# GNN and attention-MoE kernel: first stage reordered around the first row block, score products between projections, first rows of a chunk in mid-chunk

### Which function is being tuned?

```python
x = x + gnn(_layernorm(x), adj, adj, ...)          # x: 2048 x 256, adj: 2048 x 2048
x = x + ffn(_layernorm(x)[None], ...)[0]

def gnn(x, adj_a, adj_b, W_sa, a_sa, W_gcnb, b_gcnb, Wa, ba, Wb, bb):
    attn_a = sigmoid(concatenate([adj_a @ x, x], axis=1) @ Wa.T + ba)
    attn_b = sigmoid(concatenate([adj_b @ x, x], axis=1) @ Wb.T + bb)
    h = x @ W_sa
    scores = (h @ a_sa[0, :256])[:, None] + (h @ a_sa[0, 256:])[None, :]
    e = where(adj_a != 0, exp(-leaky_relu(scores, 0.01)), 0.0)
    x_a = (e / (sum(e, axis=1, keepdims=True) + 1e-05)) @ h
    x_b = adj_b @ (x @ W_gcnb) + b_gcnb
    return sigmoid(attn_a * x_a + attn_b * x_b)

# ffn: layernorm, attention of 8 heads, residual, layernorm,
#      mixture of 8 experts (top 2, capacity 410), residual
```

### Which lines change?

On SyncE's queue W_sa and a_sa come right behind the first block of x; W_gcnb gets its own semaphore, and the ten small gate and bias loads are issued by ScalarE. VectorE normalises the first block, sums the attention rows and splits the weights before it turns to the second block; statistics and rows of blocks 1 to 3 are spread between projections. TensorE turns blocks 1 to 3 after projections 2, 5 and 8 and makes the four left-score products after projections 9 and 11, in banks 0 and 1. The first exponentials, masks and halves stand among the last four projections. In the second stage the Z rows of a chunk are made two chunks later in steps 5 and 6 (before: one chunk later in step 15), NB rows in steps 9 and 10, and the Z rows of the last two chunks after it.

```diff
--- before.py
+++ after.py
@@ -141,7 +141,7 @@
         wsl_bc = W[:, 0, 0:KT * P].rearrange("p (k n) -> p k n", k=KT)
         a_bc = W[:, 1, :]
 
-        WG16 = scratch[:, 2048:2048 + KT * (WA + WB)].bitcast(F16).rearrange("p (s k n) -> p s k n", s=2, k=KT)
+        WG16 = scratch[:, 4352:4352 + KT * (WA + WB)].bitcast(F16).rearrange("p (s k n) -> p s k n", s=2, k=KT)
         wsl16 = scratch[:, 3584:3584 + KT * P].bitcast(F16).rearrange("p (s k n) -> p s k n", s=2, k=KT)
         p_sum = scratch[:, 0:2048].rearrange("p (b n) -> p b n", b=2)
         r_den = scratch[:, 4096:4352]
@@ -181,7 +181,7 @@
 
         x_in = [sem(f"x_in{i}") for i in range(4)]
         adj_in = [sem(f"adj_in{i}") for i in range(2 * QUAD)]
-        gnn_w_in, block_w_in, bias_in, experts_b_in = sem("gnn_w_in"), sem("block_w_in"), sem("bias_in"), sem("experts_b_in")
+        gnn_w_in, gnn_g_in, block_w_in, bias_in, experts_b_in = sem("gnn_w_in"), sem("gnn_g_in"), sem("block_w_in"), sem("bias_in"), sem("experts_b_in")
         moe_zeroed = sem("moe_zeroed")
         const_made = sem("const_made")
         pool_step = sem("pool_step")
@@ -365,6 +365,7 @@
         LAST = STEPS * UNITS
 
         H_BANK, G_BANK = (2, 3, 6), (4, 5, 7)
+        Z_TURNS, SL_AFTER = (2, 5, 8), (9, 11)
 
 
         QK_JOBS = [(1, 0, 0), (0, 0, 0), (1, 1, 0), (1, 0, 1), (1, 0, 2), (1, 0, 3)]
@@ -433,18 +434,10 @@
                     sp.dma_start(X[:, 4 * i:4 * i + 4, :], xv[:, 4 * i:4 * i + 4, :]).then_inc(x_in[i], 16)
 
                 load_x(0)
+                sp.dma_start(WG[:, :, 0:D], W_sa.rearrange("(k p) d -> p k d", p=P)).then_inc(gnn_w_in, 16)
+                sp.dma_start(a_bc, a_sa.to_broadcast((P, 2 * D))).then_inc(gnn_w_in, 16)
                 load_x(1)
-                sp.dma_start(WG[:, :, 0:D], W_sa.rearrange("(k p) d -> p k d", p=P)).then_inc(gnn_w_in, 16)
-                sp.dma_start(WG[:, :, WA:WA + D], W_gcnb.rearrange("(k p) d -> p k d", p=P)).then_inc(gnn_w_in, 16)
-                for w, at in ((Wa, 0), (Wb, 1)):
-                    wv_ = w.rearrange("o (s k p) -> p (o s) k", s=2, p=P)
-                    for s in range(2):
-                        for k in range(KT):
-                            c = WA + D + 2 * s + at
-                            sp.dma_start(WG[:, k, c:c + 1], wv_[:, s, k:k + 1]).then_inc(gnn_w_in, 16)
-                sp.dma_start(a_bc, a_sa.to_broadcast((P, 2 * D))).then_inc(gnn_w_in, 16)
-                sp.dma_start(gate_b[:, 0:1], ba.rearrange("(o d) -> o d", o=1).to_broadcast((P, 1))).then_inc(gnn_w_in, 16)
-                sp.dma_start(gate_b[:, 1:2], bb.rearrange("(o d) -> o d", o=1).to_broadcast((P, 1))).then_inc(gnn_w_in, 16)
+                sp.dma_start(WG[:, :, WA:WA + D], W_gcnb.rearrange("(k p) d -> p k d", p=P)).then_inc(gnn_g_in, 16)
                 load_x(2)
                 load_x(3)
 
@@ -758,26 +751,28 @@
                                      start=(n == 0 and k == 0), stop=(n == 2 and k == KT - 1))
                 ins.then_inc(proj_done, 1)
 
-            turn_rows(Z, 0, 0)
-            turn_rows(Z, 0, 1)
-            pe.wait_ge(wg_hi, 2)
-            pe.wait_ge(wg_lo, 2)
-            for c in range(4):
-                for t in range(4 * c, 4 * c + 4):
-                    project(t)
-                if c + 2 < 4:
-                    turn_rows(Z, 0, c + 2)
-
-            pe.wait_ge(proj_act, 2 * (T - 1))
-            pe.wait_ge(proj_dve, T - 1)
-            for c in range(4):
+            def make_sl(c):
+
+                pe.wait_ge(turned_kept, 8)
+                pe.wait_ge(z_lo, 8)
                 if c >= 2:
                     pe.wait_ge(sl_kept, c - 1)
                 for n, (a, q) in enumerate(PARTS):
                     for k in range(KT):
-                        ins = mm(B[6 + c % 2][:, :], wsl16[:, a, k, :], zT[:, q, k, c * BANK:(c + 1) * BANK],
+                        ins = mm(B[c % 2][:, :], wsl16[:, a, k, :], zT[:, q, k, c * BANK:(c + 1) * BANK],
                                  start=(n == 0 and k == 0), stop=(n == 2 and k == KT - 1))
                 ins.then_inc(sl_done, 1)
+
+            turn_rows(Z, 0, 0)
+            pe.wait_ge(wg_hi, 2)
+            pe.wait_ge(wg_lo, 2)
+            for t in range(T):
+                project(t)
+                if t in Z_TURNS:
+                    turn_rows(Z, 0, 1 + Z_TURNS.index(t))
+                if t in SL_AFTER:
+                    make_sl(2 * SL_AFTER.index(t))
+                    make_sl(2 * SL_AFTER.index(t) + 1)
 
 
             pe.wait_ge(proj_dve, T)
@@ -1126,6 +1121,15 @@
         @block.scalar
         def _(act):
             A = nc.scalar.activation
+            with nc.allow_non_contiguous_dma(reason="small vectors"):
+                for w, at in ((Wa, 0), (Wb, 1)):
+                    wv_ = w.rearrange("o (s k p) -> p (o s) k", s=2, p=P)
+                    for s in range(2):
+                        for k in range(KT):
+                            c = WA + D + 2 * s + at
+                            act.dma_start(WG[:, k, c:c + 1], wv_[:, s, k:k + 1]).then_inc(gnn_g_in, 16)
+                act.dma_start(gate_b[:, 0:1], ba.rearrange("(o d) -> o d", o=1).to_broadcast((P, 1))).then_inc(gnn_g_in, 16)
+                act.dma_start(gate_b[:, 1:2], bb.rearrange("(o d) -> o d", o=1).to_broadcast((P, 1))).then_inc(gnn_g_in, 16)
 
             def high_z(c):
                 for i in range(2 * c, 2 * c + 2):
@@ -1137,18 +1141,52 @@
                 A(H[:, 0, t, 0:D], B[H_BANK[t % 3]][:, 0:D], ACT.Copy, scale=1.0 / WSCALE).then_inc(proj_act, 1)
                 A(G[:, 0, t, :], B[G_BANK[t % 3]][:, 0:GW], ACT.Copy, scale=1.0 / WSCALE).then_inc(proj_act, 1)
 
+            def keep_sl(c):
+                act.wait_ge(sl_done, c + 1)
+                A(neg_sl[:, c * BANK:(c + 1) * BANK], B[c % 2][:, :], ACT.Copy, scale=-1.0 / WSCALE).then_inc(sl_kept, 1)
+
+            def make_caps(i, t0, t1):
+                act.wait_ge(neg_sr_made, i + 1)
+                A(cap_j[:, t0:t1], neg_sr[:, t0:t1], ACT.Exp, scale=LEAK).then_inc(caps_made, 1)
+
+
+            def exp_e(n):
+
+                c, jt = divmod(n, T)
+                if jt == 0:
+                    act.wait_ge(sl_kept, c + 1)
+                if n >= 4:
+                    act.wait_ge(e_lo, n - 3)
+                A(W[:, n % 4, :], neg_sl[:, c * QUAD * P:(c + 1) * QUAD * P], ACT.Exp,
+                  bias=neg_sr[:, jt:jt + 1], scale=1.0 - LEAK).then_inc(e_made, 1)
+
+            def high_e(n):
+                act.wait_ge(e_masked, n + 1)
+                if n >= 3:
+                    act.wait_ge(gnn_mm, n - 2)
+                A(E16[:, n % 3, 0, :], W[:, n % 4, :], ACT.Copy, scale=ESCALE).then_inc(e_hi, 1)
+
             high_z(0)
-            high_z(1)
             act.wait_ge(wg_summed, 1)
+            A(wsl16[:, 0], wsl_bc, ACT.Copy, scale=WSCALE).then_inc(wg_hi, 1)
+            act.wait_ge(gnn_g_in, 16 * 11)
             A(WG16[:, 0], WG[:, :, :], ACT.Copy, scale=WSCALE).then_inc(wg_hi, 1)
-            A(wsl16[:, 0], wsl_bc, ACT.Copy, scale=WSCALE).then_inc(wg_hi, 1)
             for t in range(T):
                 keep_projection(t)
-                if t in (3, 7):
-                    high_z(t // 4 + 2)
-            for c in range(4):
-                act.wait_ge(sl_done, c + 1)
-                A(neg_sl[:, c * BANK:(c + 1) * BANK], B[6 + c % 2][:, :], ACT.Copy, scale=-1.0 / WSCALE).then_inc(sl_kept, 1)
+                if t in Z_TURNS:
+                    high_z(1 + Z_TURNS.index(t))
+                if t in SL_AFTER:
+                    for c in range(2):
+                        keep_sl(2 * SL_AFTER.index(t) + c)
+                if t == SL_AFTER[1]:
+                    make_caps(0, 0, QUAD)
+                    exp_e(0)
+                if t == T - 4:
+                    exp_e(1)
+                if t == T - 3:
+                    high_e(0)
+                if t == T - 2:
+                    exp_e(2)
 
             def read_sums(c):
 
@@ -1169,18 +1207,18 @@
                 for i in range(QUAD):
                     A(xb[:, i, 0:D], xb[:, i, 0:D], ACT.Copy, scale=gt[:, i, 7:8]).then_inc(xb_gated, 1)
 
-            def make_z(c):
+            def make_z(c, h):
 
                 act.wait_ge(shift_made, c + 1)
-                for t in range(c * QUAD, (c + 1) * QUAD):
+                for t in range(c * QUAD + 2 * h, c * QUAD + 2 * h + 2):
                     A(Z[:, t, :], X[:, t, :], ACT.Identity, bias=shift[:, 0, t:t + 1], scale=rstd[:, 0, t:t + 1]).then_inc(z_made, 1)
 
-            def make_nb(c):
+            def make_nb(c, h):
 
                 for b in range(QUAD):
                     act.wait_ge(adj_turned[b], 32)
                 act.wait_ge(shift_made, c + 1)
-                for t in range(c * QUAD, (c + 1) * QUAD):
+                for t in range(c * QUAD + 2 * h, c * QUAD + 2 * h + 2):
                     A(NB[:, t, :], X[:, t, :], ACT.Identity, bias=shift[:, 1, t:t + 1], scale=rstd[:, 1, t:t + 1]).then_inc(nb_made, 1)
 
```

(92 more changed lines are left out.)

### What did one profiled run look like?

How to read it: one execution, slowest core, us unless ns; L and a number is a source line. 1 busy time by engine, 2 the same in 40 slices (tenths; PEclk the granted TensorE clock), 3 DMA queues, 4 the chain that set the end, 5 groups by cost and what they waited for, 6 DMA issues and landing times.

```text
span 929.6 us, 18535 instructions
## 1 busy us (share of the span) xinstructions
PE 834.9 (90%) x7366; PEld 477.7 (51%) x7366; DVE 663.2 (71%) x1086; ACT 561.8 (60%) x1012; POOL 514.7 (55%) x320
## 2 busy tenths in 40 slices
PE   2979999999989999999999999999678458999994
PEld 1758888785434444444444444444444325555552
DVE  5866778868758888888888888886755646576661
ACT  2455667777657666777777676766222237576670
POOL 3340010503968999999999999998233355111122
PEclk9999999999979999999999999999778559899997
DMA  7999529100650000000020000000002155644310
GB/s 185 180 194 180 92 55 292 37 1 3 145 128 1 2 2 2 2 1 2 1 92 2 2 2 2 1 1 2 1 23 97 49 183 190 233 155 141 135 38 26
DMA packets 86059, 66.93 MB, mean 72 GB/s; under 512 B 50669, under 2 KB 78664, under 8 KB 85973
## 3 DMA queue, kind: packets, MB, share of 16 engines
q1 hardware_dynamic: 80724, 51.58, 21.3%
q0 software_dynamic: 5248, 14.16, 6.4%
HBM read 44.80 MB, written 16.39 MB: 66 GB/s over the span
## 4 chain that ended last, share of the span: by engine, by line
PE 77%; DVE 5%; issue 5%; SPq 4%; POOL 3%; DMA 2%; ACT 2%; POOLq 0%; ACTq 0%; DVEq 0%
PE B L923 14%; PE B L937 14%; PE wide L802 8%; PE wide L906 8%; PE B L1119 7%; PE B L799 6%; PE wide L1105 5%; PE B L943 4%; SPq L500 3%; PE B L856 2%; PE wide L979 2%; POOL moe_x L711 1%; PE B L757 1%; DMA T<-moe_in 1%; POOL moe_in L695 1%
## 5 line engine op out<-in xcount | busy, mean ns | idle before, releaser
L1328 ACT ACTIVATE R<-B 128x512 f32<-128x512 f32 x512 | 275.2, 600 | 147.6 <-PE B L923 87.7
L1599 DVE TENSOR_REDUCE mx<-wide 128x2 f32<-128x1024 f32 x256 | 304.0, 1222 | 75.0 <-PE wide L906 73.3
L682 POOL TENSOR_TENSOR scratch<-scratch,R 128x1024 f32<-128x1024 f32 x135 | 319.9, 2370 | 17.4 <-ACT R L1328 8.0
L923 PE MATMUL B<-R 97*128 97x256 f16 x1024 | 161.2, 280 | 1.2 <-ACT R L1328 1.2
L937 PE MATMUL B<-R 128*32 128x256 f32 x2048 | 150.8, 393 | 0.0
L923 PEld LDWEIGHTS B<-R 97*128 97x128 f16 x1024 | 79.3, 99 | 103.6 <-ACT R L1328 51.7
L802 PE MATMUL wide<-R,scratch 128*128 128x257 f16 x768 | 127.2, 275 | 0.0
L799 PE MATMUL B<-R 128*128 128x258 f16 x512 | 98.9, 275 | 10.5 <-DVE scratch L1475 5.2
L718 POOL DMA_INDIRECT out_dram<-R x32 | 30.7, 958 | 114.8 <-DVE R L1740 107.5
L802 PEld LDWEIGHTS wide<-R,scratch 128*128 128x128 f16 x768 | 75.3, 98 | 10.1
L937 PEld LDWEIGHTS B<-R 128*32 128x32 f32 x2048 | 48.5, 110 | 59.5 <-ACT R L1328 32.2
(11 more groups left out here) (177 smaller groups left out, 1098.9 us busy)
## 6 DMA issues: line engine op xcount, KB each, us to landing
R<-in_L_ffn_w_dram SPq DMA_DIRECT2D x16, 1024.0 KB, 7.3
R<-in_adj_dram POOLq DMA_DIRECT2D x16, 512.0 KB, 9.5
moe_x<-blank SPq DMA_DIRECT2D x1, 3212.5 KB
moe_in<-blank SPq DMA_DIRECT2D x1, 3200.0 KB
R<-moe_x SPq DMA_DIRECT2D x8, 385.5 KB
R<-scratch SPq DMA_DIRECT2D x24, 128.0 KB, 2.4
T<-moe_in SPq DMA_DIRECT2D x8, 384.0 KB
XI<-in_x_dram SPq DMA_DIRECT2D x4, 512.0 KB, 5.2
```

What stands on the lines that cost most here:

```text
L682: nc.gpsimd.tensor_tensor(p_sum[:, u % 2], PT[:, SUM_KT[0] % PTK, :] if i == 1 else p_sum[:, u % 2], PT[:, SUM_KT[i] % PTK, :], ALU.add).t ...
L923: ins = mm(B[SCORE_BANK[m % 3]][:, j * UQ:(j + 1) * UQ], k_stack[0:HROWS + 1, h, kt * P:(kt + 1) * P], q_stack[0:HROWS + 1, h, c * UQ:(c + ...
L1328: A(PT[:, kt % PTK, pair * 2 * UQ:(pair + 1) * 2 * UQ], B[SCORE_BANK[m % 3]], ACT.Exp, scale=SCALE).then_inc(p_made, 1)
L1599: v.tensor_reduce(mx[:, :, :].rearrange("p (r j q) a -> p r q a j", r=2, j=2)[:, k // 8, k // 4 % 2, k % 4, :], slot_of(u, k)[:, :].rearra ...
```

### What were the times without the change?

| | |
|---|---|
| median of 3 runs | 938.79 us (933.11 to 940.04) |
| profiled execution, its own time | 931.36 us |
| its span | 929.6 us |
| mean granted TensorE clock | 0.943 |
| busy: PE / DVE / ACT / POOL | 90% / 71% / 60% / 55% |
| first aggregation product (L799) starts | 60.13 us |

### What did the forecast say?

VectorE was to limit the first stage until about 38 us, then TensorE. Minus 7 for aggregation's start, minus 0.5 to 1 for the dip, minus 1 at two chunk ends, plus 0.5: about minus 9, 930 us, range 923 to 938.

### Did it help?

The edit saved 0.55% of the run time.

The changed kernel took 930.03 us (median of 20 runs, 924.25 to 933.71), the kernel before 937.8 us (median of 20, 930.66 to 940.04). The ratio is 0.9945, with a 95% interval of 0.9924 to 0.9966. Ratios leave out executions over 1.5% above the fastest of their kernel. The profiled execution took 927.48 us and has a span of 925.7, against 929.6 before.

The account below looks back on a forecast made before the run.

Parts of the forecast that it names:

- First projection 7 us earlier, VectorE the limit until about 38: First stage: sums need only two loads, first projection some 7 us earlier; VectorE's statistics and rows limit until about 38 us.
- The start of aggregation, minus 7: End of first stage: 6.4 us of exponentials and masks disappear behind TensorE's products; aggregation starts near 53, not 60.13.
- The dip after the start, minus 0.5 to 1: After aggregation's start: steadier TensorE work removes part of the clock dip to 0.84, minus 0.5 to 1 us.
- The chunk ends, minus 1 at each of two: Second stage: without four rows of ScalarE ahead of the next chunk, minus 1 us at each of two chunk ends.
- The rows put off into the attention stage, plus 0.5: Attention's start: four row tiles put off from the second stage cost plus 0.5 us.
- The adjacency, just in time: First stage: GpSimd's first adjacency loads slip by about 4 us, the transposes likewise, yet arrive just in time.
- The way to slower: Transposes slip more, VectorE stops at the first mask, second chunk waits too, 6 us each: 943 us; chance of slower 0.08.

Follow-up runs that it names:

- the second stage's part alone: The kernel before with only the change's second-stage lines (Z rows two chunks later in steps 5 and 6, NB rows in 9 and 10): 933.28 us, ratio 0.9999.
- the first part alone: The changed kernel with the second stage's row making put back as before, first stage as changed: 932.35 us, ratio 0.9988; once more: 936.35 us.

### Why was the prediction right in total and wrong in its parts?

The forecast was 930 us and the median 930.03. But the sum forecast was minus 9; by the ratio of 0.9945 the gain was 5.2 us (0.0055 times 937.8), and of the terms of the sum three missed, and one source of the gain was not among them. That 930 was met is luck in good part. The times of the kernel before fall in two groups, nine of mean 932.2 and eleven of mean 939.0 us; the changed kernel's mean is 929.7. The sum started from 938.79, which is in the upper group, and against that group the kernel gained 9.3 us, against the lower one 2.5.

**The cause.** The gain has two sources. First, aggregation starts 3.6 us earlier (60.13 to 56.49): TensorE ends its work in the first stage 3.0 us earlier (54.92 to 51.94), because the first projection waits for fewer loads, and then waits 0.7 us less (5.21 to 4.55), because the first exponentials and masks are made among the last projections. In four more executions with this first stage aggregation started at 54.95 to 56.64. With this part alone the kernel gained 3.1 to 3.4 us against the kernel before, comparing group of times with group.

Second, with the new place of the rows in the second stage a stretch at the start of the attention stage, in which TensorE has half its clock, came out shorter. It lasted 6.8 us in three traces with the rows there (two of the whole change, one of the second stage's part alone) and 13.6 and 13.7 in two of the changed kernel with a further edit; in five traces with the rows at their old place it lasted 13.6, 17.1 or 27.3 us.

The 27.3 were seen in the two executions traced out of an upper group of times, 937.8 us and more in the kernel before, to which 11 of its 20 times belong; the whole change has no such group (highest 933.71). Only the 27.3 cost much time: the first half of the attention's score products for the maxima took 212.6 us with it (212.9 in the first part alone), 208.2 with 17.1, 207.1 with 13.6 and 207.2 with 6.8. That is 5.5 of the 8.1 us between the two traced executions of the kernel before.

Part of the gain is paid back at the end of the third chunk, which takes 39.34 us instead of 37.48, and behind it: in the whole change's execution of 930.13 us half clock followed there for 3.4 us, with the second stage's part alone for 6.8, and in the execution of 927.48 us not at all. So with the second stage's part alone the ratio was 0.9999 [0.9971, 1.0028].

**First projection 7 us earlier, VectorE the limit until about 38: right.** TensorE's first projection moved from 22.46 to 15.61, and the score products started at 38.63.

**The start of aggregation, minus 7: the mis-sized term.** It came to minus 3.6, for two reasons.

- The score products were put down at 4.17 us, from a piece of the chain of waits that covers 19 of their 24 products. All 24 take 5.34 us.
- The masks were taken to disappear behind TensorE. TensorE finished its projections at 51.9 and then waited 4.55 us for VectorE, whose two masks took 2.0 us each instead of 0.75. GpSimd was adding 0.5 to X meanwhile. With that pass moved ahead the masks took 0.74, TensorE waited 2.01 and aggregation started at 54.37. The hidden work was itself slowed at its new place: 2.1 us of the missing 3.4, by one execution of each.

In the same window VectorE's halves of the projections (one input in PSUM, one in SBUF) took their usual 0.41. By the Trainium skill, "SBUF — State Buffer", section "Who interferes with whom", a VectorE instruction with two SBUF inputs competes with a GpSimd instruction that reads SBUF, while one with a single SBUF input outside the two-port modes does not. The trace agrees, 2.0 against 0.75 us for the masks and 0.41 unchanged for the others. In the kernel before, the negation of the right scores, with one SBUF input, was held by the same pass too (3.07 us instead of 0.16); whether it ran in one of those modes no trace shows.

**The dip after the start, minus 0.5 to 1: wrong.** The dip only moved, from 60 to 70 us (0.84) to 50 to 60 (0.83); half clock lasted 3.4 us in both, and 6.8 in a second execution of each. TensorE waited for 4.55 us at the new start, as it had waited for 5.2 at the old one. With GpSimd's pass moved ahead, and the wait cut to 2.01, the clock did not fall there.

**The chunk ends, minus 1 at each of two: right at one, wrong at the other.** TensorE's wait at the second chunk end fell from 2.01 to 1.11 us. At the third it rose from 2.11 to 3.27, with another 0.54 six us ahead. There GpSimd splits the attention weights while VectorE masks and splits the last groups: low halves of 2.13 us instead of 0.69, and the reading of the banks waits behind them. In the kernel before the same split ran beside this chunk end and slowed one mask to 2.12, but the low halves took 0.68. The second stage's part alone has the same wait of 3.27; why the instructions meet differently with the rows at their new place stays open. With that split a chunk later the wait was 1.12 and the third chunk took 36.48 us.

**The rows put off into the attention stage, plus 0.5: the cost was there, but the effect was another.** TensorE waited 1.69 us at 231 for ScalarE. What the forecast had not seen is that the half-clock stretch came out shorter with the same change. Behind a stretch with TensorE busy 2.6 and 2.7 of 4 us (254 to 262) the changed kernel's clock fell at 264 and rose again at 271; in the kernel before it fell at 261, behind 2.60 of 4 (256 to 260), and stayed low for 13.6 us or, in another execution, 27.3. The Trainium skill, "TensorE: Matmul & The Clock Gate", section "What's actually happening", has the lower clock as the rest state, which activity lifts. These rows agree in that the fall follows a partly idle stretch. What decides how long the lower level lasts stays open: no run moved the attention's rows without moving the second stage's.

**The adjacency, just in time: right.** The first loads slipped by 4.4 us (14.07 to 18.48), the end of the first four transposes, which GpSimd waits for, only from 40.46 to 42.16, and no mask waited for one. The way to slower did come about in an experiment: with GpSimd's pass moved, the second chunk's transposes came late and a mask waited 6.01 us.

### What carries over to other kernels?

Work moved into a gap costs what it costs beside the engines that are busy there, not what it cost where it stood: before moving VectorE work with two SBUF inputs, look at what GpSimd reads at the new time. When the times of a kernel fall in groups, compare group with group and look for the stretch where the granted clock differs; a change far upstream can shift it. Removing a slow instruction is worth nothing where another chain ends later: the 3.07 us negation became 0.16 and aggregation started at 60.11 instead of 60.13.

### What was not expected of the hardware?

- A GpSimd pass of 128x1024 elements over SBUF made VectorE's masks (128x512, two SBUF inputs) take 2.0 us instead of 0.75, and a negation of 128x16 elements 3.07 us instead of 0.16.
- TensorE's half-clock stretch at the attention's start lasted 6.8, 13.6, 17.1 or 27.3 us in traces of variants of one kernel, and two executions of the same kernel differed by 13.7. Up to 13.6 us it cost nothing visible.
- In the kernel before, with eight adjacency loads issued together instead of four and four, the wait for the second chunk's last transpose ended at 97.59 us; with GpSimd's pass between the fours it ended at 79.95 and 88.89 in two executions. In the changed kernel it ended at 88.46 against 82.43, which is within the spread of those two. That the joint issue is the reason is not shown.
